# Short GpSimd memsets between the row transfers and the result transfers of an attention and mixture-of-experts kernel

### Which function is being tuned?

```python
x = x + tanh(g_xattn) * attention(layernorm(x), ctx, Wq, bq, Wk, bk, Wv, bv)
h = layernorm(x)                       # 4096 rows of 128
route = sigmoid(h @ Wr + br)           # 8 experts
chosen, weight = argmax(route), max(route)
y = gelu(h @ W1[chosen]) @ W2[chosen]  # 128 -> 512 -> 128, per row
x = x + tanh(g_ffn) * weight * y
```

### What does the change do?

GpSimd writes zeros to a tile of 128 x 400 float32 that nothing reads. It does so behind the odd row transfers, except where another small task of GpSimd already stands behind them (1, 7, 9, 13, 17, 21, 23, 25, 27, 29, 31: 11 times), and behind the odd results up to the 29th (15 times), 26 times in all. Each such memset waits on a semaphore for the one before it. Behind the last results, numbers 30 to 38, there is none.

```diff
+    PAUSED = FFN_TILES - 8
...
+        unused = sb("unused", [P, 400])
...
+        paused = sem("paused")
...
+            pauses = [0]
+
+            def pause():
+                if pauses[0]:
+                    pool.wait_ge(paused, pauses[0])
+                pauses[0] += 1
+                nc.gpsimd.memset(unused[:], 0.0).then_inc(paused, 1)
+
...
                 if at in RSTD2_AT:
                     rstd2(RSTD2_AT[at])
+                elif at % 2 and at != RSTD1_AT and at not in NORM_AT:
+                    pause()
             for j in range(FFN_TILES):
                 scatter_tile(j)
+                if j < PAUSED and j % 2:
+                    pause()
```

### What did one profiled run look like?

One profiled execution on the slowest core, in us unless ns is written; L12 is line 12 of the kernel. 1 busy time (PEld: TensorE's weight loads), 2 busy tenths in 40 slices (PEclk: granted clock), 3 DMA queues, 4 the chain that ended last, 5 costly groups with the idle time before them and its releaser, 6 DMA issues.

```text
span 138.5 us, 4110 instructions
## 1 busy us (share of the span) xinstructions
PE 125.4 (90%) x1191; PEld 111.2 (80%) x1191; DVE 82.3 (59%) x501; ACT 92.8 (67%) x213; POOL 97.2 (70%) x145
## 2 busy tenths in 40 slices
PE   5889999989999742999898999999999999999980
PEld 2558677748777630999898999999999999999970
DVE  1698999999899996693682693331343233333230
ACT  0648688667894354975697777786777877787410
POOL 7448988686988878737770577777787787755454
PEclk9999999999999955599999999999999999999998
DMA  3999999980101125114411443564311111111000
GB/s 106 245 263 277 311 367 310 293 218 22 38 26 39 59 49 134 39 47 108 126 61 47 97 117 79 138 169 118 103 57 58 39 46 39 38 43 43 15 0 0
DMA packets 20080, 15.18 MB, mean 110 GB/s; under 512 B 6607, under 2 KB 16979, under 8 KB 20059
## 3 DMA queue, kind: packets, MB, share of 16 engines
q1 hardware_dynamic: 17328, 10.59, 29.6%
q0 software_dynamic: 2272, 4.27, 9.2%
q10 hardware_dynamic: 458, 0.08, 0.3%
HBM read 10.12 MB, written 5.26 MB: 111 GB/s over the span
## 4 chain that ended last, share of the span: by engine, by line
PE 65%; DVE 13%; POOL 7%; issue 7%; DMA 4%; ACT 2%; SPq 1%; ACTq 0%; POOLq 0%; DVEq 0%
PE banks_o L1282 24%; PE banks_v L1273 13%; PE bank_q L1273 7%; PE bank_p L1273 6%; PE bank_x L1265 4%; POOL scratch L425 3%; DMA tok<-scratch 2%; DMA x_all<-in_x_dram 2%; PE bank_q L1175 2%; DVE rows L713 2%; DVE stats L614 2%; PE banks_o L1219 2%; POOL rows L421 1%; PE banks_v L1195 1%; PE bank_s L1184 1%
## 5 line engine op out<-in xcount | busy, mean ns | idle before, releaser
L425 POOL DMA_INDIRECT scratch<-rows,row_at x32 | 31.6, 987 | 15.1 <-DVE row_at L692 7.2
L1282 PE MATMUL banks_o<-w_sb,hT 128*128 x312 | 41.5, 277 | 0.4 <-issue 0.3
L1282 PEld LDWEIGHTS banks_o<-w_sb,hT 128*128 128x128 f32 x312 | 37.9, 192 | 0.9 <-issue 0.6
L935 DVE SCALAR_TENSOR_TENSOR tok<-banks_o,tok 128x128 f32<-128x128 f32 x39 | 13.6, 348 | 40.9 <-PE banks_o L1282 39.4
L486 ACT COPY w_now<-w_sb 128x512 f32 x39 | 23.7, 608 | 4.3 <-issue 3.2
L439 POOL DMA_INDIRECT out_dram<-tok x21 | 20.7, 984 | 6.4 <-issue 5.2
L439 POOL DMA_INDIRECT out_dram<-tok,token_at x18 | 17.7, 982 | 10.0 <-issue 5.5
L1273 PE MATMUL banks_v<-toknT,w_now 128*128 128x128 f32 x160 | 21.8, 281 | 0.0
L1273 PEld LDWEIGHTS banks_v<-toknT,w_now 128*128 128x128 f32 x160 | 20.3, 199 | 0.0
L544 ACT ACTIVATE tokn<-tok 128x128 f32<-128x128 f32 x39 | 18.9, 484 | 2.0 <-DMA tok<-scratch 2.0
L550 ACT ACTIVATE hT<-banks_v 128x512 f32<-128x512 f32 x20 | 11.9, 596 | 9.6 <-PE banks_v L1273 9.6
(11 more groups left out here) (172 smaller groups left out, 221.8 us busy)
## 6 DMA issues: line engine op xcount, KB each, us to landing
tok<-scratch SPq DMA_DIRECT2D x39, 66.0 KB, 2.0
x_all<-in_x_dram SPq DMA_DIRECT2D x8, 256.0 KB, 4.5
w_sb<-in_L_ffn_W_dram SPq DMA_DIRECT2D x1, 2048.0 KB, 10.4
ctx<-in_ctx_dram SPq DMA_DIRECT2D x8, 128.0 KB, 4.3
scratch<-pad_rows SPq DMA_DIRECT2D x1, 528.0 KB, 17.1
scratch<-rows,row_at POOLq DMA_INDIRECT x32, 2.5
out_dram<-tok POOLq DMA_INDIRECT x21
out_dram<-tok,token_at POOLq DMA_INDIRECT x18
```

What stands on the lines that cost most here:

```text
L425: nc.gpsimd.indirect_dma_start(out=scratch, out_offset=bass.IndirectOffsetOnAxis(ap=row_at[:, g * GT + t:g * GT + t + 1], axis=0), in_=row ...
L935: nc.vector.scalar_tensor_tensor(out=tok[j][:, 0:D], in0=y_ps[j % 2], scalar=tok[j][:, SCALE:TOKEN], in1=tok[j][:, 0:D], op0=ALU.mult, op1 ...
L1282: last = nc.tensor.matmul(y_ps[j % 2], hT[j % DEEP][:, c * P:(c + 1) * P], w2_sb[:, bass.ds(w_at[j] + c * D, D)], start=(c == 0), stop=(c ...
```

### What were the times without the change?

| quantity | value |
|---|---|
| time, median of 3 runs | 140.16 us (139.89 to 140.49) |
| profiled execution, its own time | 140.31 us |
| span of its profile | 138.5 us |
| TensorE matmul busy | 125.4 us, 90% |
| GpSimd busy | 97.2 us, 70% |
| ScalarE busy | 92.8 us, 67% |
| VectorE busy | 82.3 us, 59% |
| 32 row transfers on GpSimd (L425) | 31.6 us, 987 ns each |
| 39 result transfers on GpSimd (L439) | 38.4 us, about 983 ns each |

### What was predicted before the run?

TensorE bounds the expert stage at about 1.90 us a tile, but GpSimd ends the launch with little room. 2.3 us at the end plus 0.4 at the expert stage's start give 2.7, so 142.9 us, range 141.3 to 144.2.

### What happened to the run time?

Change in run time: +0.98%.

| quantity | before | after |
|---|---|---|
| time, median of the timed runs | 140.16 us (139.52 to 141.57, 19 runs) | 141.66 us (140.89 to 143.28, 19 runs) |
| ratio after to before, 95% interval | | 1.0098 (1.0070 to 1.0126) |
| profiled execution, its own time | 140.31 us | 140.98 us |
| span of its profile | 138.5 us | 139.2 us |

The kernel became slower by 1.37 us by the ratio (0.98 to 1.77), 1.50 by the medians.

The account below looks back on a forecast made before the run.

Parts of the forecast that it names:

- the price of a memset: On GpSimd between two transfers: 0.44 + 0.20 - 0.30 and a few hundredths, about 0.4 us for each memset.
- the forecast's sum: At the launch's end 2.3 us and at the expert stage's start 0.4, in sum 2.7 us, so 142.9 us.
- GpSimd wouldn't catch up before the memsets stop: Among the results: with 15 memsets GpSimd needs about 1.49 us each, so it stays behind TensorE until they stop.
- The strongest way to the other side: GpSimd's end: memset costing 0.2 us or less hides in issue time, time stays 140.3 us; chance within 0.5%: 0.08.
- the early memsets move the expert stage by some 0.4 us: Start of expert stage: the memset behind row transfer 7 moves the whole stage by some 0.4 us.
- the path that the forecast named: Memset behind row transfer 7 delays the reciprocal, VectorE's scaling at 43.82 and the first tile table, by some 0.4 us.
- the memsets behind transfers 21 to 27 vanish: On GpSimd between row transfers 21 and 27: these memsets fall ahead of a 4.5 us wait and cost nothing.

### Why the forecast had the direction right and the size double

**The main cause.** GpSimd has 39 results to send, one each 1.29 us, and starts behind all row transfers. Unhindered it would send the last one at 131.4 us; VectorE's last tiles let it go only at 135.9, so 4.5 us were free. The 17 memsets behind the last row transfers and among the results, at 0.31 us each, take 5.3 us and overdraw that by 0.8 us, the larger part of the 1.37 us that were measured. With these 17 alone the kernel took 0.98 us more (0.45 to 1.51); with 33 of them 5.1 us more than with 17, as 16 x 0.31 asks; with all 26 at their places but at a third of the length, where one costs 0.09 us, GpSimd waited for tiles at the end again and the time was within its uncertainty of before (ratio 1.0019, 0.9974 to 1.0064). That is shown.

**The term that was mis-sized: the price of a memset.** The forecast took 0.4 us: 0.44 for the memset, 0.20 for the gap behind it in place of 0.30, and a transfer of 1.03 in place of 0.98, all read from what follows a computing instruction of GpSimd. The memset took 0.464 us, near enough. But the gap was 0.17 us, the memset's record begins some 0.03 us ahead of the end of the transfer before it, and the transfer behind it took the usual 0.98. The pair of results grew by 0.31 us. 0.09 us less is little, but 17 memsets multiply it to 1.5 us, and that is set against slack that doesn't change: 17 x 0.4 = 6.8 leaves 2.3 us of cost, 17 x 0.31 = 5.3 leaves 0.8. With this one term put right the forecast's sum, 0.8 for the end and 0.4 for the start, is 1.2 us in place of 2.7, against the measured 1.37 (0.98 to 1.77). The time, 141.66 us, fell inside the range of 141.3 to 144.2, near its lower end.

**That GpSimd wouldn't catch up before the memsets stop** held: result 30 starts at 126.25 us in place of 121.45, and no wait for a tile opens behind it.

**The strongest way to the other side**, that a memset of 0.2 us or less lets GpSimd catch up and leaves the time as it was, is what the 128x128 memsets showed at 0.09 us each. By the slack the turn lies at 4.5 / 17 = 0.26 us, an estimate; no memset between 0.09 and 0.31 us was run. The memset of 128x400 lies beyond it.

**That the early memsets move the expert stage by some 0.4 us** came out near in size: the nine memsets behind row transfers 1 to 27 alone cost 0.56 us (0.03 to 1.09). The traces don't bear out the path that the forecast named, so the agreement is partly luck. It had the memset behind row transfer 7 delay a reciprocal, by that the first table, and by that all tiles. The first table's load is indeed issued 0.25 us later (50.28 us in place of 50.03), but the first tile came earlier in that execution, not later: ScalarE normalised it at 52.25 us in place of 53.25. From that load's issue to the normalisation the traces show anything from 1.9 to 3.2 us, and 0.25 us is lost in that. What the traces add is a later place: the four memsets behind row transfers 7, 9, 13 and 17 let the last transfer of groups 3 and 4 start at 60.06 us in place of 58.76, and ScalarE waits 1.09 us for the load of tile 5, where before it waited for nothing. The same wait is in the trace with the early memsets alone (1.92 us) and in none of the traces with late memsets alone.

That this wait is the whole of the 0.56 us is argued, not shown. A wait of ScalarE is a cost only where TensorE, which has the expert stage's work in line, runs dry by it. From 60 to 76 us, where the second stage begins, TensorE was busy 15.17 us before the change and 14.77 to 15.44 in the traces without any wait at tile 5; with the early memsets alone it was busy 14.09, so it stood idle longer there by 0.68 us or more. In the changed kernel it was busy 15.04: in the profiled execution the wait of 1.09 us took nothing from it that is clear of the spread, and whether it does in other executions isn't shown. A single long memset behind row transfer 13, which delays the same transfers by 2 us, cost 0.86 us (0.42 to 1.31), and the same one behind transfer 21, ahead of a wait, cost nothing (0.07 us, -0.37 to 0.52). But the one behind 13 also stopped VectorE, and ScalarE did not wait at tile 5. 70 one-element memsets meant to avoid that cost 0.48 us (0.01 to 0.94), with the wait at tile 5 of 0.80 us and still a VectorE instruction of 1.33 us. That the short memsets cost by holding VectorE is therefore a rival that stays open.

**That the memsets behind transfers 21 to 27 vanish** held: the long one behind 21 shows it, with which GpSimd still waited 3.2 us ahead of transfer 28. In the changed kernel it waited 3.6 us there, against 4.5 before.

### What carries over to other kernels?

An engine that ends behind the others and has work in line has a fixed slack: what is added to it is free up to that slack and then shows one to one, so the price of one small instruction has to be known to a few hundredths of a microsecond once it is multiplied by 17. Take that price from the cadence of the whole line with the instruction in it where a trace has one, and not from sums of durations and gaps of other instructions. When an experiment adds a dummy load to an engine, look in its trace at what the others do meanwhile: a dummy that was to delay one queue stopped a second engine.

### What was not expected of the hardware?

A VectorE instruction can be held until a GpSimd memset ends, though the two write different tensors. With the memset of 128x2400 from 51.45 to 53.57 us, a VectorE tensor_scalar of 1x9 elements took 2.74 us in place of 0.15 and ended at 53.59. With the same memset from 65.34 to 67.46 us in the kernel that had it behind transfer 21, another one took 0.62 in place of 0.16, to 67.48, but five VectorE instructions before it ran during the memset at their usual length, among them a tensor_scalar that read from PSUM (66.61 us, 0.14):

```profile
66.86 0.62 DVE L843 TENSOR_SCALAR n_tiles<-count_up 1x8 int32<-1x8 int32 x1
```

In the kernel after, short memsets held two such instructions: one from 41.43 to 41.89 us, 0.46 in place of 0.17, and one from 70.35 to 70.84 us, 0.49 in place of 0.15. The second stands ahead of a table that came at the same time as before (70.88 against 70.87), though VectorE had been 0.21 us ahead until then; what either costs no run shows. The Trainium skill, "SBUF — State Buffer", section "Who interferes with whom", says that VectorE and GpSimd share a pair of SBUF ports under an exclusive lock, that tensor_scalar among others can take it when its operands meet certain conditions, and that the loser waits for the whole instruction. These traces agree: the held instructions end within 0.03 us of the memset's end. One thing stays open: the record of 2.74 us starts 0.60 us ahead of the memset, while GpSimd was issuing a row transfer (50.49 to 51.45 us), and the trace doesn't show what held the instruction until the memset began.

One-element memsets overlap on GpSimd: 24 of them, 89 ns each in the record, took 0.74 us together, some 0.03 us each, and 70 took 2.05 us.
